# A two-step graph network on one core: the end of the P table's store, the moment its split is made, and who fetches two tiles of the first iteration

## The chip, the cores and the metric

The kernel runs on one core of a Trainium2 chip. The metric is the time of the whole program on the device, in microseconds; lower is better. The core has five engines that work at the same time and wait for each other by semaphores: TensorE (PE), VectorE (DVE), ScalarE (ACT), GpSimd (POOL) and SyncE (SP). DMAs are issued by SP, ACT and POOL; POOL issues the indirect ones, which gather rows by index.

## What is computed

3125 nodes with 128 channels, 53125 edges sorted by their target. The nodes are normalized, then two message steps follow, each

```
h = max(layernorm(x), 0)
repeat 2 times:
    m_ij = relu(concat(h[src], h[dst], edge_attr) @ We1 + be1) @ We2 + be2
    h    = h + segment_sum(m_ij, dst)
out = x + h + bias
```

The kernel splits We1 by rows: P = h @ We1[source rows] and Q = h @ We1[target rows] are made once per step for all nodes (25 tiles of 128 nodes). For an edge only the row P[src], the row Q[dst] and the 32 edge channels are then added. We2 is applied after the segment sum, to whole nodes.

## The kernel before

**Stages.** An opening stage normalizes x and makes P and Q of step 0; then come two steps of 26 iterations each, and one iteration treats U = 4 groups of 512 edges (TILES = 4 tiles of 128).

**Opening.** The 25 node tiles go in 7 batches (six of 4 tiles, the last of 1). For each batch PE makes the product (L565), ACT copies it from PSUM to `base_tab` (`stage_table`, L386), first for all of P, then for all of Q, and SP stores it to `p_tab` (L280) and to `q_tab` (L286). Between the stores of P and Q, SP loads the inputs of the groups 2 and 3. POOL may start to gather when all 7 batches of P have landed. When Q is staged, ACT writes the window numbers to PSUM (L420), then builds the picks of groups 0 and 1 (L448, L451), and only then makes the first of three bf16 parts of P (`part_first`, L392, 7 times, with `set_degrees`, L437, after the fourth). DVE makes the other two parts (`split`, L867, L869, L871) in the first iteration of step 0, spread over its four groups by `SPLIT_AT`. The three parts together hold P in bf16 pieces in the memory of the core (`p_parts`).

**One group.** PE makes the pre-activation from Q and the edge channels by a one-hot matrix called picks (`pre_activation`, L614); POOL has gathered the P rows of its tiles (`gath`, L346); DVE adds both (`add_gathered`, L916); ACT applies relu (L455); DVE has built the one-hot of the targets (`build_sum_onehot`, L902); PE sums the messages of a window of 64 nodes (`sum_messages`, L644, in step 0 also the degrees, L650), and DVE adds them to `msgT` (`add_messages`).

**Rows fetched by PE.** In the groups 1 and 3 of an iteration the last of the four tiles isn't gathered by POOL. PE fetches its rows from `p_parts` by a one-hot product over all 25 node tiles (`fetch_rows`, L624), in two pieces of 12 and 13 matmuls: the pieces of u = 0, 1 serve group 1, those of u = 2, 3 group 3. For that PE spreads the source numbers of both tiles over the partitions (`spread_ids`, L632), DVE builds a one-hot in four pieces (`build_src_onehot`, L886) and afterwards adds up the three parts of the result (`join_rows`, L893). Before the change the first iteration of step 0 has none of this: POOL gathers all 16 tiles (`whole`), and semaphores are set ahead by hand.

**What sets the order.** Every engine runs its instructions in the order of the program; the order of the opening and of the loop is written out by hand. Each step's loop also updates one node tile per iteration from the fourth on (L689, L690).

## Time and profile before

| | us |
|---|---|
| median of 3 runs | 967.01 (966.97 to 967.8) |
| the profiled execution itself | 967.03 |
| its span, first to last instruction | 965.2 |
| PE busy | 908.4 (94%) |
| POOL busy | 708.6 (73%) |
| DVE busy | 567.4 (59%) |
| ACT busy | 436.2 (45%) |

Times in the timeline count from the first instruction; "idle before" tells how long an engine had nothing to do before an instruction and what released it.

### The profile page before, as it was taken

The numbers are of one execution on the slowest core, as the hardware profiler recorded it, in microseconds if no ns is written. First come the engines' busy times: TensorE is split into PE (matmuls) and PEld (weight loads), VectorE is DVE, ScalarE is ACT, GpSimd is POOL, SyncE is SP. The second block draws the span as 40 slices with busy tenths as digits, with TensorE's granted clock in tenths as the row PEclk, the third lists the DMA queues.
The fourth block names the chain that finished last, engine by engine and source line by source line (L and its number), as shares of the span: only waits on it lengthen the run. The fifth ranks groups of instructions, "written<-read, shape, count | busy, mean of one in ns | idle before, by whom it ended". The sixth has DMA issues, their size and how long they took to land.

```text
span 965.2 us, 25649 instructions
## 1 busy us (share of the span) xinstructions
PE 908.4 (94%) x6711; PEld 705.5 (73%) x6711; DVE 567.4 (59%) x1279; ACT 436.2 (45%) x785; POOL 708.6 (73%) x756
## 2 busy tenths in 40 slices
PE   5499999999999999999999899999999999999997
PEld 5377777777777777777767677777777777777776
DVE  7365566666666566666555555655655656555554
ACT  4644435434444354354344444444444544444443
POOL 6677777777777777767737777777777777777774
PEclk9679999999999999999989999999999999999998
DMA  6534444444444444444433444444434444444442
GB/s 178 152 100 110 115 106 119 111 111 115 112 114 108 112 114 113 108 113 111 112 80 103 108 107 111 107 111 106 114 103 113 107 111 107 113 104 115 104 112 59
DMA packets 118534, 106.85 MB, mean 111 GB/s; under 512 B 53686, under 2 KB 86844, under 8 KB 118508
## 3 DMA queue, kind: packets, MB, share of 16 engines
q0 software_dynamic: 23392, 47.95, 20.3%
q1 hardware_dynamic: 82492, 52.75, 20.2%
q10 hardware_dynamic: 12624, 5.84, 2.1%
q8 instruction: 12, 0.20, 0.1%
q14 instruction: 14, 0.11, 0.0%
HBM read 98.24 MB, written 8.19 MB: 110 GB/s over the span
## 4 chain that ended last, share of the span: by engine, by line
PE 48%; DMA 30%; POOL 9%; issue 6%; DVE 4%; ACT 1%; SPq 0%; POOLq 0%; DVEq 0%; ACTq 0%
PE bank L624 22%; DMA gath<-p_tab,src_idx 22%; PE bank L614 10%; PE bank L644 9%; POOL gath L346 9%; DMA src_idx<-src_groups 8%; PE bank L650 2%; DVE act_in L916 2%; PE bank L689 1%; PE bank L690 1%; PE bank L565 1%; PE bank L632 1%; SPq L249 0%; DVE rest L867 0%; POOL norm L333 0%
## 5 line engine op out<-in xcount | busy, mean ns | idle before, releaser
L346 POOL DMA_INDIRECT gath<-p_tab,src_idx x731 | 692.3, 947 | 244.1 <-issue 191.0
L455 ACT ACTIVATE act_in<-act_in 128x512 f32<-128x512 f32 x208 | 129.9, 625 | 278.4 <-DVE act_in L916 276.0
L624 PE MATMUL bank<-p_parts,src_onehot 128*128 128x384 bf16 x1275 | 229.2, 331 | 7.3 <-DVE gath L893 4.6
L614 PEld LDWEIGHTS bank<-rhs,lhs 97*128 97x128 f32 x1664 | 216.7, 195 | 23.8 <-issue 8.0
L614 PE MATMUL bank<-rhs,lhs 97*128 97x128 f32 x1664 | 224.0, 278 | 8.8 <-DVE act_in L916 7.0
L916 DVE TENSOR_TENSOR act_in<-bank,gath 128x512 f32<-128x512 f32 x208 | 142.3, 684 | 151.8 <-DMA gath<-p_tab,src_idx 115.3
L624 PE MATMUL bank<-p_parts,hT 128*128 128x384 bf16 x1250 | 224.7, 331 | 2.3 <-DVE gath L893 1.4
L644 PE MATMUL bank<-onehot,act_in 128*128 128x64 f32 x1664 | 210.7, 270 | 1.4 <-DVE msgT L930 0.7
L644 PEld LDWEIGHTS bank<-onehot,act_in 128*128 128x128 f32 x1664 | 204.3, 193 | 1.8 <-issue 1.7
L448 ACT ACTIVATE lhs<-dst_rows,window_neg 64x512 f32<-64x512 int32 x208 | 147.6, 709 | 84.8 <-DVE tile_out L966 72.0
L624 PEld LDWEIGHTS bank<-p_parts,src_onehot 128*128 128x128 bf16 x1275 | 121.1, 100 | 84.7 <-issue 7.6
L624 PEld LDWEIGHTS bank<-p_parts,hT 128*128 128x128 bf16 x1250 | 118.6, 100 | 77.4 <-issue 5.7
L451 ACT ACTIVATE lhs<-lhs 64x512 f32<-64x512 f32 x208 | 131.0, 630 | 6.6
L886 DVE TENSOR_TENSOR src_onehot<-bank,node_ids 128x1536 bf16<-128x1536 bf16 x102 | 100.7, 987 | 51.6 <-PE bank L632 43.4
L886 DVE TENSOR_TENSOR hT<-bank,node_ids 128x1536 bf16<-128x1536 bf16 x100 | 97.8, 978 | 0.0
L902 DVE TENSOR_TENSOR onehot<-rel,bank 128x256 f32<-128x256 f32 x208 | 84.7, 407 | 16.1 <-ACT deg_one L437 16.1
L893 DVE TENSOR_REDUCE gath<-bank 128x128 f32<-128x384 f32 x101 | 55.8, 552 | 51.1 <-PE bank L624 47.7
L930 DVE TENSOR_TENSOR msgT<-msgT,bank 128x64 f32 x208 | 43.8, 211 | 55.6 <-PE bank L644 27.8
L483 ACT ACTIVATE p_parts<-tile_out 128x128 f32 (+1 forms) x23 | 7.1, 310 | 133.1 <-DVE tile_out L953 127.5
L928 DVE TENSOR_TENSOR deg_one<-deg_one,bank 1x64 f32 x104 | 21.3, 204 | 47.3 <-DVE gath L893 43.2
L650 PE MATMUL bank<-onehot,ones 128*1 128x64 bf16 x416 | 29.1, 191 | 0.0
L693 PE MATMUL bank<-w,msg_tile 128*128 128x128 f32 x46 | 11.0, 321 | 17.9 <-ACT msg_tile L462 12.3
(87 smaller groups left out, 302.4 us busy)
## 6 DMA issues: line engine op xcount, KB each, us to landing
dst_rows<-dst_row SPq DMA_DIRECT2D x208, 128.0 KB
lhs<-edge_t SPq DMA_DIRECT2D x208, 64.0 KB
gath<-p_tab,src_idx POOLq DMA_INDIRECT x731
rhs<-q_tab SPq DMA_DIRECT2D x208, 32.0 KB
src_idx<-src_groups SPq DMA_DIRECT2D x208, 2.0 KB
p_tab<-base_tab SPq DMA_DIRECT2D x6, 256.0 KB, 2.3
q_tab<-base_tab SPq DMA_DIRECT2D x6, 256.0 KB, 3.7
p_tab<-tile_out ACTq DMA_DIRECT2D x23, 64.0 KB
```

The source lines that it names most:

```text
L346: nc.gpsimd.indirect_dma_start(gath[:, u, j, :], None, p_tab[s], bass.IndirectOffsetOnAxis(ap=src_idx[:, u, j:j + 1], axis=0)).then_inc(ga ...
L448: nc.scalar.activation(picks, dst_rows[:, u, :], ACT.Abs, bias=window_neg[:, bass.ds(k, 1)]).then_inc(dst_far_ready, 1)
L451: nc.scalar.activation(picks, picks, ACT.Relu, bias=1.0, scale=-1.0).then_inc(picks_built, 1)
L455: nc.scalar.activation(act_in[:, u, :, :], act_in[:, u, :, :], ACT.Relu).then_inc(relu_done, 1)
L614: last = nc.tensor.matmul(bank[PRE_BANK[u]][:, j * C:(j + 1) * C], lhs[:, u, j * P:(j + 1) * P], rhs[:, u, :], start=True, stop=True)
L624: last = nc.tensor.matmul(fetched, src_onehots[u // SPREAD][:, t, :], p_parts[s][:, t, :, :].rearrange("p k c -> p (k c)"), start=(t == 0) ...
L644: last = nc.tensor.matmul(m[:, 0:WINDOW], act_in[:, u, j, :], onehot[:, u, j, :], start=(j == 0), stop=(j == TILES - 1))
L650: last = nc.tensor.matmul(m[0:1, WINDOW:2 * WINDOW], ones[:, :].bitcast(bf16)[:, 1:2], half, start=(j == 0), stop=(j == TILES - 1))
L886: nc.vector.tensor_tensor(src_onehots[u // SPREAD][:, t0:t1, :], src_ids[u // SPREAD].unsqueeze(1).to_broadcast([P, t1 - t0, P]), node_ids ...
L893: nc.vector.tensor_reduce(gath[:, PE_GROUPS[f], TILES - 1, :], fetched.rearrange("p (k c) -> p c k", k=PARTS), AX.X, ALU.add).then_inc(row ...
L902: nc.vector.tensor_tensor(onehot[:, u, :, :], rel[:, bass.ds(k, 1), :].rearrange("p g j -> p (g j)").unsqueeze(2) .to_broadcast([P, TILES, ...
L916: nc.vector.tensor_tensor(act_in[:, u, :, :].rearrange("p j c -> p (j c)"), bank[PRE_BANK[u]][:, :], gath[:, u, :, :].rearrange("p j c -> ...
```

## The change

1. SP stores only the first five batches of P; the last two (`BY_ACT`) are issued from ACT's queue, right after ACT has staged P.
2. ACT makes the first bf16 part of each batch of P in the loop that stages Q, one after the other, and converts the source numbers (`fetch_ids`) before it. Before, both came after the picks of groups 0 and 1.
3. DVE splits batches 0 to 3 before the first iteration and 4 to 6 within its first two groups. It no longer waits for the degrees there; that wait stands before the first use of them.
4. The first iteration fetches its two tiles on PE as all later ones do: PE spreads the numbers, DVE builds four pieces of one-hot and joins twice, PE does 50 more fetch matmuls, and POOL gathers 14 tiles, not 16. In this iteration the fetch of a group stands after its pre-activation on PE, and the second piece waits for all seven batches of the split (`PARTS_FOR`).

```diff
+BY_ACT = (5, 6)
-SPLIT_AT = [range(0, 2), range(2, 4), range(4, 6), range(6, 7)]
+SPLIT_AT = [range(4, 6), range(6, 7), range(0), range(0)]
+PARTS_FOR = [3, 7]
@@ SP @@
             for b, (t0, n) in enumerate(BATCHES):
+                if b in BY_ACT:
+                    continue
                 sp.wait_ge(p_staged, b + 1)
                 sp.dma_start(p_v[0][:, t0:t0 + n, :], base_tab[:, t0:t0 + n, 0, :]).then_inc(p_stored[0], 16)
@@ POOL @@
-                        windowed_group(s, 0, u, s == 0, whole=s == 0)
+                        windowed_group(s, 0, u, s == 0)
@@ ACT @@
+            for b in BY_ACT:
+                t0, n = BATCHES[b]
+                act.wait_ge(p_staged, b + 1)
+                act.dma_start(p_v[0][:, t0:t0 + n, :], base_tab[:, t0:t0 + n, 0, :]).then_inc(p_stored[0], 16)
+            act.wait_ge(fetch_in, 16)
+            act.wait_ge(ident_ready, 1)
+            nc.scalar.activation(ident16[:, :], ident[:, :], ACT.Copy)
+            nc.scalar.activation(fetch_ids[:, :], fetch_src[:, :], ACT.Copy, bias=float(ID_BASE)
+                                 ).then_inc(fetch_ids_ready, 1)
+            act.wait_ge(p_staged, len(BATCHES))
             for b, (t0, n) in enumerate(BATCHES):
+                part_first(t0, n)
                 stage_table(b, t0, n, 1, q_prod, q_staged)
@@ PE, windowed_iteration @@
                     pre_activation(s, i, u, first and s == 0)
+                    if first and s == 0:
+                        if u < SPREAD:
+                            pe.wait_ge(parts_ready, PARTS_FOR[u])
+                        fetch_rows(s, i, u)
@@ DVE, windowed_iteration @@
-                    if opening:
-                        split_first(SPLIT_AT[u])
                     if u >= 1 or not first:
                         ...
                         add_gathered(s, seq, it, (u - 1) % U, opening)
+                    if opening:
+                        split_first(SPLIT_AT[u])
+                    if opening and u == 1:
+                        build_src_onehot(s, i, u + 1)
...
-                    elif u in PE_GROUPS and not opening:
+                    elif u in PE_GROUPS:
                         join_rows(s, i, PE_GROUPS.index(u))
@@ DVE, before the steps @@
-                dve.wait_ge(deg_ready, 1)
...
-                dve.sem_inc(rows_joined, FETCHES)
-                dve.sem_inc(src_onehot_ready, U)
+                split_first(range(0, 4))
+                build_src_onehot(0, 0, 0)
```

How this moves instructions is shown at three places. First ACT, from the end of P's staging on. Before, the six large copies of Q follow at once:

```order
L386 ACTIVATE base_tab<-bank 128x4x128 [waits p_prod]
L386 ACTIVATE base_tab<-bank 128x128 [waits p_prod]
L386 ACTIVATE base_tab<-bank 128x4x128 [waits q_prod] x6
L386 ACTIVATE base_tab<-bank 128x128 [waits q_prod]
L420 ACTIVATE bank<-window_ids 128x64 [waits q_staged]
```

Now two stores and the two conversions stand ahead of them, and a copy to `p_parts` stands ahead of each:

```order
L389 ACTIVATE base_tab<-bank 128x128 [waits p_prod]
L423 DMA p_tab<-base_tab 128x4x128 [waits p_staged]
L423 DMA p_tab<-base_tab 128x128 [waits p_staged]
L426 ACTIVATE ident<-ident 128x128 [waits ident_ready,fetch_in]
L427 ACTIVATE fetch_ids<-fetch_src 128x54
L395 ACTIVATE p_parts<-base_tab 128x4x128 [waits p_staged]
L389 ACTIVATE base_tab<-bank 128x4x128 [waits q_prod]
L395 ACTIVATE p_parts<-base_tab 128x4x128
L389 ACTIVATE base_tab<-bank 128x4x128 [waits q_prod]
```

The window numbers, for which DVE and PE wait, have moved behind 14 copies in place of 7. Second DVE, from its first work after the opening on (a split is the three rows `rest`, `p_parts`, `p_parts`). Before, the degrees stand in its first wait:

```order
L902 TENSOR_TENSOR onehot<-rel,bank 128x256 [waits q_prod,msg_zero,pool_norm_done,deg_ready,ids_placed,ids_ready]
L867 TENSOR_TENSOR rest<-base_tab,p_parts 128x512 [waits first_parts]
L869 TENSOR_SCALAR p_parts<-rest 128x4x128 [waits split_link]
L871 TENSOR_TENSOR p_parts<-rest,p_parts 128x4x128 [waits split_link]
```

Now the splits come first and without that wait; after the fourth follow pieces of one-hot for the fetch:

```order
L872 TENSOR_TENSOR rest<-base_tab,p_parts 128x512 [waits parts_ready,first_parts]
L874 TENSOR_SCALAR p_parts<-rest 128x4x128 [waits split_link]
L876 TENSOR_TENSOR p_parts<-rest,p_parts 128x4x128 [waits split_link]
L892 TENSOR_TENSOR src_onehot<-bank,node_ids 128x1536 [waits src_spread]
L892 TENSOR_TENSOR src_onehot<-bank,node_ids 128x1664
L908 TENSOR_TENSOR onehot<-rel,bank 128x256
L872 TENSOR_TENSOR rest<-base_tab,p_parts 128x512 [waits parts_ready,first_parts]
```

Third PE, from the fold of the weights on. Before, the pre-activations of groups 0 and 1 follow it, and then the wait for the first sum of DVE:

```order
L588 MATMUL bank<-w1sd,be_col 1x256
L614 MATMUL bank<-rhs,lhs 128x128 [waits picks_built,window_in0]
L614 MATMUL bank<-rhs,lhs 128x128 x3
L614 MATMUL bank<-rhs,lhs 128x128 [waits picks_built,window_in1]
L614 MATMUL bank<-rhs,lhs 128x128 x3
L614 MATMUL bank<-rhs,lhs 128x128 [waits sum_done,picks_built,window_in2]
```

Now the numbers are spread first, and a piece of the fetch stands behind each pre-activation:

```order
L592 MATMUL bank<-w1sd,be_col 1x256
L636 MATMUL bank<-ident,fetch_ids 128x128 [waits fetch_ids_ready]
L636 MATMUL bank<-ident,fetch_ids 128x128
L618 MATMUL bank<-rhs,lhs 128x128 [waits picks_built,window_in0]
L618 MATMUL bank<-rhs,lhs 128x128 x3
L628 MATMUL bank<-p_parts,src_onehot 128x384 [waits src_onehot_ready,parts_ready]
L628 MATMUL bank<-p_parts,src_onehot 128x384 x11
L618 MATMUL bank<-rhs,lhs 128x128 [waits picks_built,window_in1]
L618 MATMUL bank<-rhs,lhs 128x128 x3
L628 MATMUL bank<-p_parts,src_onehot 128x384 [waits src_onehot_ready,parts_ready]
L628 MATMUL bank<-p_parts,src_onehot 128x384 x12
```

PE's second piece of the fetch now stands ahead of the pre-activation of group 2, and waits for the whole split.

## Rows read from the trace of the kernel before

**Rows 1.** Busy time by stretch: us; then PE, PEld, DVE, ACT, POOL busy (count), clock, DMA

```profile
55.00:60.00 5.00, 5.00 (x26) 3.12 (x26) 3.20 (x7) 2.55 (x5) 3.78 (x5) 0.61 0.40 102
...
300.00:350.00 50.00, 50.00 (x394) 38.87 (x392) 31.93 (x76) 23.34 (x45) 37.81 (x41) 1.00 0.44 113
```

**Rows 2.** Timeline of PE in an iteration of step 0: start, us, engine, line

```profile
310.53 2.12 PE L624 MATMUL bank<-p_parts,hT 128*128 128x384 bf16 x12
312.49 1.06 PE L614 MATMUL bank<-rhs,lhs 97*128 97x128 f32 x8
313.39 1.00 PE L644 MATMUL bank<-onehot,act_in 128*128 128x64 f32 x8
...
314.53 0.70 PE L689 MATMUL bank<-w,msg_tile 128*128 128x256 f32 x2
```

**Rows 3.** Timeline: group 64's last gather, and DVE's sum that uses it

```profile
314.40 0.95 POOL L346 DMA_INDIRECT gath<-p_tab,src_idx  x1 [0.30 <-DVE act_in L916]
...
324.07 0.67 DVE L916 TENSOR_TENSOR act_in<-bank,gath 128x512 f32<-128x512 f32 x1
```

**Rows 4.** Waits at the change of step, 450 to 520: us in total, times, longest

```profile
POOL gath L346 <- DMA p_tab<-tail_out: 12.1, 1, 12.1
```

**Rows 5.** Timeline of the opening, ACT's engine and its DMA issues (ACTq)

```profile
0.72 1.67 ACTq L402 DMA_DIRECT2D x_sb<-x  x3
...
20.55 0.77 ACT L386 ACTIVATE base_tab<-bank 128x512 f32<-128x512 f32 x2 [0.24 <-PE bank L565]
...
28.56 0.23 ACT L420 ACTIVATE bank<-window_ids 128x64 f32<-128x64 f32 x1
...
33.07 2.17 ACT L392 ACTIVATE p_parts<-base_tab 128x512 bf16<-128x512 f32 x4
```

**Rows 6.** Timeline of the opening: SP's stores of P, and POOL's first gather

```profile
13.49 8.64 SPq L280 DMA_DIRECT2D p_tab<-base_tab  x7
...
26.42 1.16 POOL L346 DMA_INDIRECT gath<-p_tab,src_idx  x1 [6.67 <-DMA p_tab<-base_tab]
```

**Rows 7.** DMA issues, 0 to 60: KB each, median us to landing

```profile
p_tab<-base_tab SPq DMA_DIRECT2D x1, 64.0 KB, 3.9
```

**Rows 8.** Timeline of the first iteration, DVE

```profile
38.32 0.42 DVE L902 TENSOR_TENSOR onehot<-rel,bank 128x256 f32<-128x256 f32 x1 [16.08 <-ACT deg_one L437]
38.66 0.68 DVE L867 TENSOR_TENSOR rest<-base_tab,p_parts 128x512 f32<-128x512 f32 x1
...
40.64 0.69 DVE L867 TENSOR_TENSOR rest<-base_tab,p_parts 128x512 f32<-128x512 f32 x1
...
42.44 0.41 DVE L902 TENSOR_TENSOR onehot<-rel,bank 128x256 f32<-128x256 f32 x1
...
51.25 0.68 DVE L916 TENSOR_TENSOR act_in<-bank,gath 128x512 f32<-128x512 f32 x1
...
52.18 0.28 DVE L867 TENSOR_TENSOR rest<-base_tab,p_parts 128x128 f32<-128x128 f32 x1
...
53.09 0.68 DVE L916 TENSOR_TENSOR act_in<-bank,gath 128x512 f32<-128x512 f32 x1
...
53.69 0.95 DVE L886 TENSOR_TENSOR src_onehot<-bank,node_ids 128x1536 bf16<-128x1536 bf16 x1
```

**Rows 9.** Timeline of PE from its first pre-activations into the second iteration

```profile
37.05 3.78 PE L614 MATMUL bank<-rhs,lhs 97*128 97x128 f32 x16 [1.87 <-DMA rhs<-q_tab]
47.37 2.05 PE L614 MATMUL bank<-rhs,lhs 97*128 97x128 f32 x8 [6.53 <-DVE act_in L916]
...
55.95 3.56 PE L624 MATMUL bank<-p_parts,src_onehot 128*128 128x384 bf16 x12
...
61.38 2.29 PE L624 MATMUL bank<-p_parts,src_onehot 128*128 128x384 bf16 x13
```

**Rows 10.** Busy time by stretch, a pause of PE in step 1 and what follows

```profile
533.40:536.80 3.40, 1.43 (x11) 0.91 (x10) 2.13 (x4) 1.87 (x3) 2.79 (x3) 1.00 0.38 101
536.80:540.20 3.40, 3.40 (x15) 2.50 (x13) 3.16 (x7) 1.10 (x2) 2.48 (x4) 0.50 0.33 86
```

More of the change, by code:

```diff
@@ L215, in rows_before @@
         def rows_before(s, i, u):
-            first = s == 0 and isinstance(i, int) and i == 0
             closed = u >= SPREAD and (s > 0 or (isinstance(i, int) and i == ITERS))
-            return by_dma[u] * (s * ITERS + i) + (TILES - by_dma[u]) * ((not first) + closed)
+            return by_dma[u] * (s * ITERS + i) + (TILES - by_dma[u]) * closed
         def outside_flag(eng):
@@ L511, in _ @@
                     build_picks(0, 0, u, True)
-                act.wait_ge(p_staged, len(BATCHES))
                 copy_turned()
-                for t0, n in BATCHES[:4]:
-                    part_first(t0, n)
                 set_degrees()
-                for t0, n in BATCHES[4:]:
-                    part_first(t0, n)
                 copy_folded()
-                act.wait_ge(ident_ready, 1)
-                act.wait_ge(fetch_in, 16)
-                nc.scalar.activation(ident16[:, :], ident[:, :], ACT.Copy)
-                nc.scalar.activation(fetch_ids[:, :], fetch_src[:, :], ACT.Copy, bias=float(ID_BASE)
-                                     ).then_inc(fetch_ids_ready, 1)
                 for s in range(STEPS):
@@ L620, in fetch_rows @@
                 pe.wait_ge(src_onehot_ready, U * (s * ITERS + i) + u + 1)
-                if u % SPREAD == 0:
+                if u % SPREAD == 0 and not (isinstance(i, int) and s == 0 and i == 0 and u == 0):
                     pe.wait_ge(rows_joined, FETCHES * (s * ITERS + i) + u // SPREAD)
@@ L703, in windowed_iteration @@
                         pe.wait_ge(src_onehot_ready, U * (s * ITERS + i) + U)
-                        if first and s == 0:
-                            pe.wait_ge(fetch_ids_ready, 1)
                         spread_ids(i + 1)
@@ L748, in _ @@
             with pe.If(flag == 0):
-                pe.sem_inc(src_spread, 1)
-                pe.sem_inc(rows_fetched, U)
                 fold_w2()
+                pe.wait_ge(fetch_ids_ready, 1)
+                spread_ids(0)
                 for s in range(STEPS):
@@ L759, in _ @@
                     if s == 0:
-                        pe.wait_ge(parts_ready, len(BATCHES))
                         pe.wait_ge(fold_ready, 3)
@@ L883, in build_src_onehot @@
                     dve.wait_ge(src_spread, s * ITERS + i + 1)
-                dve.wait_ge(rows_fetched, U * (s * ITERS + i) + u - U + 1)
+                if not (isinstance(i, int) and s == 0 and i == 0):
+                    dve.wait_ge(rows_fetched, U * (s * ITERS + i) + u - U + 1)
                 t0, t1 = FETCH[u]
@@ L976, in windowed_iteration @@
                             dve.sem_inc(src_onehot_ready, U - SPREAD)
-                    elif u < U - 1 and not opening and not (first and u + 1 < SPREAD):
+                    elif u < U - 1 and not (opening and u == 1) and not (first and s > 0 and u + 1 < SPREAD):
                         build_src_onehot(s, i, u + 1)
                     build_sum_onehot(s, i, u, opening)
-                    if opening:
-                        split_first(SPLIT_AT[u])
                     if u >= 1 or not first:
@@ L992, in windowed_iteration @@
                         dve.sem_inc(rows_joined, 1)
-                    elif u in PE_GROUPS and not opening:
+                    elif u in PE_GROUPS:
                         join_rows(s, i, PE_GROUPS.index(u))
+                    if opening and u == 3:
+                        dve.wait_ge(deg_ready, 1)
                     if u >= 3 or not first:
```

## The prediction

> **What bounds the kernel now.** I read the busy times by stretch first, then the timelines of PE, POOL and DVE, and the waits at the change of step.
>
> In step 0 PE has no free time: 50.00 of 50 us between 300 and 350, at clock 1.00 [rows 1]. POOL is close behind, since one gather takes 0.95 + 0.30 = 1.25 us and an iteration has 14, so 17.5 us. But POOL isn't late anywhere in that step: the last gather of group 64 is issued at 314.40 and ends at 315.35, while DVE first uses its rows at 324.07, 8.7 us later [rows 3]. The reader is to see in this that the end of step 0 is the start of PE's unbroken work plus a fixed sum, and that gathers could come up to about 8 us later, or earlier, without a trace. Step 1 begins with POOL, which waits 12.1 us for the last P rows of step 0 to be stored [rows 4]. Those rows are made after PE's last sums. So a shift of PE's steady work in step 0 goes through to the end of the program one for one, and nothing else in the opening does.
>
> When does this steady work begin? Iteration 1 starts on PE with its first fetch at 55.95, still at the lower clock for most of it (0.61 on the mean of 55 to 60) [rows 1, 9]. To compare starts at one clock I go back from the second fetch, at 61.38: a fetch of 12 matmuls takes 312.49 - 310.53 = 1.96 us at the upper clock, a pre-activation 0.90, a sum with its degrees 1.14 [rows 2]. 61.38 - 4.00 = **57.4** is when iteration 1 would have started at full clock.
>
> Before that PE mostly waits: it has done two pre-activations from 37.05 on (3.78 us), then sits 6.53 us until DVE's first sum at 46.5 [rows 9]. DVE in its turn sat 16.08 us, last of all for the degrees, and starts at 38.32 [rows 8]. The change fills both holes.
>
> **ACT's part.** The stores: three issues on ACT took 1.67 us, 0.56 each [rows 5], so two hold ACT for 1.1 us. ACT is free at 21.3 (20.55 + 0.77) and was idle then until PE's first copy of Q, so part of this lies in a hole. SP had issued its seven by 22.13 (13.49 + 8.64), POOL's first gather came at 26.42, and the last small store took 3.9 us to land [rows 6, 7]. What is late is the landing, not the issue: with ACT the two stores go out at about the same time (21.2 to 22.4), and SP is merely free 1 us sooner for its loads, which then share the DMA engines with them. The landing moves by -1 to +1 us; both ends lie within POOL's 8 us, so this part costs and brings 0.
>
> The Trainium skill (Trainium Kernel Development and Optimization, Key Constraints) says that DMAs of all issuing engines run on the same DMA engines and that several issuers only save issue time. By that rule too the landing wouldn't come sooner; the trace doesn't show ACT and SP storing together.
>
> The loop with Q: four copies to `p_parts` took 2.17 us, 0.54 each [rows 5]; I take the same for the copies out of PSUM. After the stores (22.4) come two small conversions, about 0.2 each as the 0.23 of the window numbers, then 12 large and 2 small copies: 12 x 0.54 + 2 x 0.2 = 6.9. That makes 29.7 for the end of Q and about 29.9 for the window numbers, 1.1 later than before (28.56 + 0.23 = 28.79). DVE then starts its splits at about **30.0** in place of 38.66, where it had also built a one-hot. Bounds: 29.4 if ACT overlaps more of the stores, 30.8 if the PSUM copies take 0.60 each.
>
> Q's last store and the window loads behind it move by about as much, but each copy of Q is now spaced by 1.1 us rather than pressed together, so the first pre-activation comes near 37 as before. It has no say: the fetch behind it needs DVE's one-hot at 38.7. The 2.9 us of `set_degrees` are needed only by the first add of messages, over 15 us later: 0.
>
> **DVE up to the whole split.** From 30.0: a split with another behind it takes 40.64 - 38.66 = 1.98, one with other work behind 42.44 - 40.64 = 1.80 [rows 8]. Batches 0 to 3: 3 x 1.98 + 1.80 = 7.7, so 37.7. Two pieces of one-hot, 0.95 or less each [rows 8], 1.9: 39.6. The sum's one-hot, 38.66 - 38.32 = 0.34: 40.0. Batches 4 and 5, 3.8: 43.8. One-hot and first sum, 52.18 - 51.25 = 0.93: 44.7. Batch 6, 53.09 - 52.18 = 0.91: **45.6**. The first sum begins about 2.5 us earlier than the old one at 46.5.
>
> **PE.** Spreading is done before 37. Pre-activation 0, then the first fetch from about 38.7 at the lower clock (twice 1.96 = 3.9) to 42.6, pre-activation 1 (1.8) to 44.4. Then PE waits some 1.2 us for the whole split. From 45.6 on it has work without a gap: fetch of 13 (13/12 x 1.96 = 2.12), pre-activation (0.90), fetch of 12 (1.96), sum (1.14), two short transposes (two of 128 columns against twelve of 384: 0.11), pre-activation (0.90), fetch of 13 (2.12), sum (1.14): 10.4 us at full clock, with semaphores 10.5. Nothing of DVE is late behind this: a join takes less than the pre-activation that covers it; if that cover were gone it would cost under 1 us.
>
> At full clock throughout, iteration 1 would start at 56.1, which is 1.3 us earlier than 57.4. But what is the clock? After the wait for the split PE may be at the lower level. In step 1 a stretch with PE busy 1.43 of 3.40 us was followed by one at 0.50 [rows 10]; the new wait of 1.2 us at 44.4 is of this kind, if shorter. The piece of 13 at the lower clock costs 2.1 more: **58.2, which is +0.8 us**. If the pre-activation behind it is slow as well, 0.9 more: +1.7. I take +0.8, since rows 9 and 10 show both levels to be near.
>
> The Trainium skill (TensorE: Matmul & The Clock Gate, HAM oscillation) says that waits between bursts of matmuls can send the clock down, so that each burst starts slow. By that rule the sum is +0.8 or +1.7 rather than -1.3; rows 10 agree with it for a longer pause.
>
> POOL loses two gathers, 2.5 us, off the path [rows 3].
>
> **The rivals.**
> *Clock and ACT both late (slower).* The place is PE's wait between pre-activation 1 and the second piece. If ACT's loop takes 0.60 per copy, the split is whole at 46.4 instead of 45.6; the wait then is 2 us, as long as PE's pause of 3.40 - 1.43 in [rows 10], after which the clock did fall. Price: 0.8 + 2.1 + 0.9 at the lower clock against -1.3, so +2.5: 969.5. It decides from a wait of about 2 us on. For it speaks that PE was half idle in such a stretch; against it, that the 3.9 us of fetch ahead of the wait are dense.
> *The clock is up and stays up (faster).* The fetch from 38.7 on is dense work, and the clock is high before 45.6 and survives the wait. With ACT at its lower bound (-0.6): -1.3 to -1.9, and -0.4 more if the first fetch was quick already; 965.3. Against it: before the change the clock stayed down through 3.78 us of pre-activations and everything up to 58.9 (a mean of 0.61 over 55 to 60 is 1.1 us at 1.00 and the rest at 0.50 [rows 1]).
> *POOL counts after all (faster).* If gathers set the end of step 0, two of them less are 2.5 us: 964.5. Rows 3 speak against it, and full PE in rows 1.
> *The stores on ACT do nothing.* That is in the forecast: 0 us, and it gives the same 967.8.
>
> **How the numbers follow.** The profiled execution took 967.03 us, the median of the runs is 967.01, so both are one. Forecast: 967.03 + 0.8 = **967.8**, chance 0.57, with a range of its own of 966.3 to 968.9. Slower rival 969.5: 0.25. Clock stays up, 965.3: 0.13. POOL, 964.5: 0.05. A measurement of this kernel can tell about 0.2%, or 1.9 us, from no change. Faster by more than that (under 965.1): POOL and half of the clock's case, some 0.13. Slower by more (over 968.9): the slower rival, 0.25. Within: 0.62. The range from 964.5 to 970.0 takes in both rivals and leaves about 0.15 out, mostly above, where PE and DVE may each lose a little more.
>
> **What would show it.** DVE's first split near 30.0; the last part of the split near 45.6; POOL's first gather within 1 us of 26.4; PE's second fetch starting at about 45.7, with LDWEIGHTS or matmuls of 384 columns at 0.32 us each if the clock is low and 0.16 if it is high; iteration 1 starting at about 58.2 counted at full clock; step 0's iterations unchanged at PE 50.00 of 50. I am wrong if the splits start much later than 31, if a wait stands on PE in iteration 0 beyond the one at 44.4, if iteration 1 starts before 56 or after 60, or if the shift at iteration 1 isn't found again at POOL's first gather of step 1.

## The result and the profile after

| | before | after |
|---|---|---|
| median of 20 runs each, us | 966.50 (965.29 to 967.88) | 968.96 (966.33 to 971.07) |
| ratio, 95% interval | | 1.0028 (1.0022 to 1.0034) |
| the profiled execution, us | 967.03 | 970.98 |
| its span | 965.2 | 966.9 |
| time outside the span, in it | 1.83 | 4.08 |

The change makes the kernel 2.5 us slower. The forecast was 967.8, which is +0.8 against the profiled execution before; 968.96 lies within the range of 964.5 to 970.0 and just above the forecast's own range, which ended at 968.9. Every run also lists the span of its core, so the +2.5 us can be taken apart without a profile:

| median over runs | time | span | time less span |
|---|---|---|---|
| before (35 runs of the first experiments) | 966.44 | 964.60 | 1.89 (1.79 to 1.97) |
| after (20 runs) | 968.96 | 965.00 | 4.00 (3.51 to 4.44) |

Some 2.1 of the 2.5 us lie outside the span, where the prediction had no term at all. The span itself grew by 0.4 us, which is little beside its scatter from run to run: 963.1 to 967.4 before and 962.4 to 967.2 after. The profiled execution after, with 966.9, is one of the longest.

The page of the kernel after, its span and busy times, engine PE first:

```profile
span 966.9 us, 25755 instructions
...
PE 917.5 (95%) x6763; PEld 709.1 (73%) x6763; DVE 572.9 (59%) x1285; ACT 435.9 (45%) x785; POOL 705.7 (73%) x754
...
PEclk9799999999999999999979999999999999999998
```

PE does 9.1 us more (917.5 against 908.4), and that work fits into the hole it had in the opening. PE's timeline there, against [rows 9] (columns: start, us, engine, line, operation, count, idle before and its releaser):

```profile
36.70 2.07 PE L618 MATMUL bank<-rhs,lhs 97*128 97x128 f32 x8 [0.42 <-DMA rhs<-q_tab]
38.98 3.86 PE L628 MATMUL bank<-p_parts,src_onehot 128*128 128x384 bf16 x12 [0.20 <-DVE src_onehot L892]
42.67 1.06 PE L618 MATMUL bank<-rhs,lhs 97*128 97x128 f32 x8
45.68 3.96 PE L628 MATMUL bank<-p_parts,src_onehot 128*128 128x384 bf16 x13 [1.95 <-DVE p_parts L876]
49.48 1.06 PE L618 MATMUL bank<-rhs,lhs 97*128 97x128 f32 x8
50.38 2.11 PE L628 MATMUL bank<-p_parts,hT 128*128 128x384 bf16 x12
...
57.80 2.12 PE L628 MATMUL bank<-p_parts,src_onehot 128*128 128x384 bf16 x12
...
61.79 1.47 PE L628 MATMUL bank<-p_parts,src_onehot 128*128 128x384 bf16 x8
```

The wait for the whole split stands at 45.68, as forecast, with 1.95 us in place of 1.2. The same in the busy times by stretch (us; PE, PEld, DVE, ACT, POOL busy with counts; clock, DMA share, GB/s), against [rows 1]:

```profile
40.00:45.00 5.00, 3.73 (x18) 2.15 (x16) 4.75 (x10) 0.18 (x1) 3.82 (x4) 0.74 0.38 105
45.00:50.00 5.00, 4.32 (x18) 2.49 (x19) 1.75 (x4) 1.70 (x3) 3.78 (x4) 0.66 0.42 123
50.00:55.00 5.00, 5.00 (x42) 3.97 (x42) 4.07 (x7) 2.71 (x5) 2.60 (x3) 1.00 0.25 68
...
300.00:350.00 50.00, 50.00 (x391) 38.83 (x389) 32.03 (x77) 22.92 (x44) 37.81 (x41) 1.00 0.44 112
```

The clock rose while PE did the first piece (the pre-activation behind it takes 1.06, not 2.07), and fell after the wait (3.96 for 13 matmuls, 2.29 at the upper level). From 49.4 on it is up, and iteration 1 starts at 57.80 at full clock: +0.4 against 57.4 (57.38 unrounded). The steady iterations are as before, 50.00 of 50. DVE, against [rows 8]:

```profile
30.14 0.69 DVE L872 TENSOR_TENSOR rest<-base_tab,p_parts 128x512 f32<-128x512 f32 x1 [7.40 <-ACT bank L434]
...
37.88 1.88 DVE L892 TENSOR_TENSOR src_onehot<-bank,node_ids 128x1536 bf16<-128x1536 bf16 x2
...
45.33 0.29 DVE L876 TENSOR_TENSOR p_parts<-rest,p_parts 128x128 bf16<-128x128 f32 x1
```

The first split starts at 30.14 and the last part is done at 45.33 + 0.29 = 45.62; forecast were 30.0 and 45.6. ACT, against [rows 5]:

```profile
21.05 0.77 ACT L389 ACTIVATE base_tab<-bank 128x512 f32<-128x512 f32 x2 [0.24 <-PE bank L569]
21.68 1.23 ACTq L423 DMA_DIRECT2D p_tab<-base_tab  x2
23.01 0.31 ACT L426 ACTIVATE ident<-ident 128x128 bf16<-128x128 f32 x1 [1.20 <-issue]
...
29.88 0.23 ACT L434 ACTIVATE bank<-window_ids 128x64 f32<-128x64 f32 x1
```

ACT's last copy of P starts at 21.05 here, at 20.55 in [rows 5]. Nothing of the change stands ahead of it, and over all fourteen profiles it scatters from 19.86 to 21.05. Counted from it, iteration 1 starts after 36.75 us, and after 57.38 - 20.55 = 36.83 before the change. So the +0.4 at iteration 1 is this execution's late opening; the change itself gives -0.1 there.

POOL's first gather, against [rows 6], is the one mark of the opening outside its bound:

```profile
28.01 1.16 POOL L349 DMA_INDIRECT gath<-p_tab,src_idx  x1 [7.76 <-DMA p_tab<-base_tab]
```

Behind iteration 1 the shift doesn't stay the same. At the change of step I compare DVE's last `act_in` of step 0 (the sum of pre-activation and gathered rows), PE's last sum of step 0, DVE's last addition to `msgT`, the first tail product (PE's product with `msgT` for the last nodes) and POOL's first gather of step 1. Before:

```profile
491.86 0.69 DVE L916 TENSOR_TENSOR act_in<-bank,gath 128x512 f32<-128x512 f32 x1 [0.45 <-PE bank L614]
...
495.16 0.28 PE L650 MATMUL bank<-onehot,ones 128*1 128x64 bf16 x4
...
495.71 0.20 DVE L930 TENSOR_TENSOR msgT<-msgT,bank 128x64 f32 x1
...
495.96 0.49 PE L679 MATMUL bank<-w,msgT 128*128 128x128 f32 x2 [0.53 <-DVE msgT L930]
...
500.88 0.94 POOL L346 DMA_INDIRECT gath<-p_tab,src_idx  x1 [12.11 <-DMA p_tab<-tail_out]
```

and after:

```profile
492.27 0.69 DVE L922 TENSOR_TENSOR act_in<-bank,gath 128x512 f32<-128x512 f32 x1 [0.46 <-PE bank L618]
...
495.57 0.28 PE L654 MATMUL bank<-onehot,ones 128*1 128x64 bf16 x4
...
496.46 0.22 DVE L936 TENSOR_TENSOR msgT<-msgT,bank 128x64 f32 x1 [0.27 <-issue]
...
496.74 0.80 PE L683 MATMUL bank<-w,msgT 128*128 128x128 f32 x2 [0.89 <-DVE msgT L936]
...
502.89 0.94 POOL L349 DMA_INDIRECT gath<-p_tab,src_idx  x1 [13.68 <-DMA p_tab<-tail_out]
```

Up to 495 the shift is +0.41, that of iteration 1. Then the wait for DVE's last addition is 0.36 longer: DVE itself stands idle for 0.27 us ahead of it, and no wait that the profile shows explains this (`issue`). After that the tail products run at the lower clock (0.80 for two where before had 0.49), which takes 502.89 - 496.74 = 6.15 us in place of 500.88 - 495.96 = 4.92. Together the shift is +2.0 at POOL's gather. In these two executions the books close: +0.41 (iteration 1) + 0.36 + 1.23 (change of step) - 0.3 (step 1: 464.0 against 464.3) + 2.25 (outside the span) = +3.95, and 970.98 - 967.03 = 3.95. Of these terms the first is the late opening, and the lower clock at the change of step is also found in a kernel without the change, as shown below.

### The profile page after: what moved, and what is told of

The parts are those of the page before. It is cut to its first block, busy times and chain, and to the rows that moved or that the text cites. A ratio compares the mean times of both kernels' runs of the same rounds, so it can differ in the third digit from the quotient of the medians.

```text
span 966.9 us, 25755 instructions
## 1 busy us (share of the span) xinstructions
PE 917.5 (95%) x6763; PEld 709.1 (73%) x6763; DVE 572.9 (59%) x1285; ACT 435.9 (45%) x785; POOL 705.7 (73%) x754
## 4 chain that ended last, share of the span: by engine, by line
PE 49%; DMA 28%; POOL 11%; issue 7%; DVE 3%; ACT 1%; SPq 1%; POOLq 0%; ACTq 0%; DVEq 0%
PE bank L628 22%; DMA gath<-p_tab,src_idx 19%; POOL gath L349 11%; PE bank L618 10%; PE bank L648 9%; DMA src_idx<-src_groups 9%; PE bank L654 2%; PE bank L693 1%; PE bank L694 1%; DVE act_in L922 1%; PE bank L569 1%; PE bank L636 1%; SPq L250 0%; ACT base_tab L389 0%; DVE rest L872 0%
## 5 line engine op out<-in xcount | busy, mean ns | idle before, releaser
L628 PE MATMUL bank<-p_parts,src_onehot 128*128 128x384 bf16 x1300 | 235.0, 333 | 8.3 <-DVE gath L899 3.3
L628 PE MATMUL bank<-p_parts,hT 128*128 128x384 bf16 x1275 | 229.0, 331 | 3.3 <-DVE gath L899 2.6
L618 PEld LDWEIGHTS bank<-rhs,lhs 97*128 97x128 f32 x1664 | 214.0, 192 | 14.6 <-issue 0.8
L618 PE MATMUL bank<-rhs,lhs 97*128 97x128 f32 x1664 | 220.9, 276 | 0.4 <-DMA rhs<-q_tab 0.4
L628 PEld LDWEIGHTS bank<-p_parts,src_onehot 128*128 128x128 bf16 x1300 | 123.7, 101 | 88.7 <-issue 9.1
```

Of the source, the lines that this page charges most:

```text
L618: last = nc.tensor.matmul(bank[PRE_BANK[u]][:, j * C:(j + 1) * C], lhs[:, u, j * P:(j + 1) * P], rhs[:, u, :], start=True, stop=True)
L628: last = nc.tensor.matmul(fetched, src_onehots[u // SPREAD][:, t, :], p_parts[s][:, t, :, :].rearrange("p k c -> p (k c)"), start=(t == 0) ...
```

## The experiments

The runs were made on three chips, one per group of four; each group has its own runs of the kernel before (medians 966.44, 967.56 and 966.57 us), and ratios are against these. A ratio's interval is the 95% one. "PE matmuls in the program" counts them as the code lists them, both branches of PE together; each also has a weight load.

### What is paid outside the span

**The kernel before again**, with no edit at all, to see what two copies of one program differ by.

> The kernel before, unchanged. It is there to learn how much of each run's time lies outside its span. In the profiled executions that was 967.03 - 965.2 = 1.8 us before the change and 970.98 - 966.9 = 4.1 us after it. Theory L (most of the 2.5 us lies outside the span, in the start or end of the program): here every run has about 1.8 us outside, and spans of 964 to 966. Theory I (the loss lies inside the iterations): the time outside varies by itself and is about 4 us in some runs here too, and the spans are some 2 us shorter than the 965.0 of the changed kernel.

Measured: 0.9997 (0.9988 to 1.0006), span 965.0, outside 1.85 us. Differences under 0.1% are not told apart by this many runs, but the time outside the span scatters by less than 0.2 us here (1.79 to 1.97) and is a far sharper measure.

**Unused code in PE's program.** The kernel before with 50 fetch matmuls in the branch for unordered edges, which is never taken:

```diff
@@ PE @@
             with pe.Else():
+                for _ in range(2):
+                    for t in range(NODE_TILES):
+                        nc.tensor.matmul(bank[5][:, 0:PARTS * C], src_onehots[0][:, t, :], ...)
                 fold_w2()
```

> The kernel before with 50 fetch matmuls more in PE's branch for unordered edges, which is never taken: the program is longer by what the change adds to PE, and executes what it did. Theory L, if it is the length of PE's program that counts: about 4 us outside the span and +2 us against before, span unchanged. Theory I, or L by another engine's program or by the order of code: time and span as before, within 0.1%.

Measured: 1.0016 (1.0007 to 1.0024), span 964.55 as before, outside **3.52** (3.10 to 3.94) in place of 1.89. Code that never runs costs 1.6 us, somewhat less than the 2 us of my theory and than the 2.1 us that the change lost there.

**Unused code in DVE's program.** 100 instructions in DVE's untaken branch:

```diff
@@ DVE @@
             with dve.Else():
+                for k in range(100):
+                    nc.vector.tensor_tensor(rest[:, k % BATCH, :], ...)
                 dve.wait_ge(all_nodes_ready, 1)
```

> The kernel before with 100 unused instructions in DVE's branch for unordered edges, about as many as the unused ones on PE (50 matmuls with their weight loads). Theory L for PE alone: 1.85 us outside the span, time as before. If it is the length of the whole program that counts: 3 to 4 us outside, time about +1.5 us as with PE's unused code.

Measured: 1.0002 (0.9993 to 1.0011), outside 1.87. About as many instructions more on DVE cost nothing, so it isn't the size of the program as a whole.

**Half of the unused matmuls** (`range(1)` for `range(2)` in the second experiment's edit):

```diff
-                for _ in range(2):
+                for _ in range(1):
                     for t in range(NODE_TILES):
```

> The kernel before with 25 unused fetch matmuls in TensorE's branch that is never taken, half of what the second experiment had. Nothing that is executed changes. Theory A (every instruction of TensorE's program costs a little outside the span): 1.87 + (3.52 - 1.87) / 2 = 2.7 us outside the span, ratio 1.0008. Theory B (there is a length up to which nothing is paid, and the kernel before lies below it): either 1.87 us as before, or 3.5 us as with 50 matmuls, and not 2.7.

Measured: 0.9991 (0.9982 to 1.0001), outside 1.86. Theory A is out: 25 more matmuls cost nothing, 50 cost 1.6 us. There is a step between them.

**PE's untaken branch left out**, in the kernel before and in the changed one. The computation of unordered edges is missing in both; for the edges given here all is computed.

```diff
@@ PE @@
             with pe.Else():
                 fold_w2()
-                pe.wait_ge(fold_ready, 3)
-                for s in range(STEPS):
-                    with pe.Fori(0, GROUPS) as g:
-                        general_group(s, g)
...
```

> The kernel before with TensorE's branch for unordered edges (never taken here) left out. Nothing that is executed changes. Theory A (every instruction costs): the time outside the span falls below 1.87 us, by about as much as the branch has instructions; ratio under 1. Theory B (a length up to which nothing is paid): 1.87 us stays, ratio 1.000.

> The changed kernel with TensorE's branch for unordered edges (never taken here) left out; what is executed is the change as it is. If the extra time outside the span comes from the length of TensorE's program alone, it falls from 4.0 to 1.87 us, and what is left is the change's effect inside the span, 965.0 - 964.6 = +0.4 us, ratio 1.0004 (the forecast's term of +0.8 us would be 1.0008). If the ratio stays at 1.0028, the time lost has another cause.

Measured: before 0.9995 (0.9986 to 1.0005), outside 1.88; after **1.0000 (0.9988 to 1.0012)**, outside 1.87, span 964.65 against 964.70. With the branch gone the changed kernel is as fast as the one before. All of the measurable loss was outside the span; inside, the change is worth 0 within 1.2 us. The numbers in order, with the kernels of the second part below:

| kernel | PE matmuls in the program | time less span |
|---|---|---|
| before, short | 948 | 1.88 |
| after, short | 1000 | 1.87 |
| after, stores on SP and wait by batch, short | 1000 | 1.87 |
| before | 1072 | 1.85 to 1.89 |
| split early, without the fetch | 1072 | 1.87 |
| before + 25 | 1097 | 1.86 |
| before + 50 | 1122 | 3.52 |
| after | 1124 | 4.00 |
| after, stores on SP | 1124 | 3.60 |
| after, wait by batch | 1124 | 3.88 |
| after, both | 1124 | 3.63 |

What is done in that time no record shows, as it lies outside the first and last instruction. Each profile also counts the packets that bring instructions during the span; on one of the two queues they are 12 before and 13 after, but also 12 with the 50 unused matmuls (3.52 us) and 13 in the kernel with the early split and no fetch (1.87 us), so they don't tell the two kinds apart. The Trainium skill (Runtime: NRT & Kernel Launch, Instruction fetch mechanics) says that an engine fetches its instructions in blocks of 256, and that TensorE holds 2048 of them. A step between two lengths agrees with blocks; that a block is what is paid for, no run here shows. Nor do these lengths tell whether it is the length that counts or where the program's end falls.

### What is paid and gained inside it

**P's stores back to SP.** The changed kernel, with only its first part undone:

```diff
-BY_ACT = (5, 6)
+BY_ACT = ()
```

> The changed kernel with all seven stores of P on SP's queue again. My theory: the stores on ACT bring nothing to the span and hold ACT for some 1.4 us ahead of Q (issues 21.68 to 22.91, next copy at 23.01), so DVE's first split comes about 1 us earlier, at 29.1, and iteration 1 on PE too: about 0.7 to 1.0 us faster than the changed kernel in the span. Rival: SP frees its loads too late, Q's stores and the first pre-activation become late and nothing is won; the time is that of the changed kernel within 0.3 us. POOL's first gather should come at 26.5, not 28.0.

Measured: 1.0015 (1.0006 to 1.0023), span 964.3, outside 3.60. The span is 0.7 us shorter than the changed kernel's, as expected, but the interval of the time is 0.8 us to either side here and 0.6 us in the changed kernel. In the profile DVE's first split comes at 29.20, which is 8.91 us behind ACT's last copy of P at 20.29, against 9.09 after the change (30.14 - 21.05). So the stores hold back the split by 0.2 us, not by 1; the rest is the earlier opening. POOL's first gather came at 25.93. **The stores alone**, put on ACT in the kernel before:

```diff
+BY_ACT = (5, 6)
@@ SP @@
             for b, (t0, n) in enumerate(BATCHES):
+                if b in BY_ACT:
+                    continue
@@ ACT @@
+            for b in BY_ACT:
+                t0, n = BATCHES[b]
+                act.wait_ge(p_staged, b + 1)
+                act.dma_start(p_v[0][:, t0:t0 + n, :], ...).then_inc(p_stored[0], 16)
```

> The kernel before with one part of the change alone: the stores of P's last two batches issued by ScalarE. The prediction's step: landing -1 to +1 us, covered by GpSimd's 8 us, so 0. Rival: in the changed kernel GpSimd's first gather came 1.6 us later than before, and 2.1 later than with the stores on SyncE; that is covered too. But ScalarE itself is held for up to 1.1 us by the issues, and in the kernel before the degrees, for which VectorE waits last before its first sum, stand behind its copies: then iteration 1 and the span move by +0.5 to +1.0 us, ratio 1.0005 to 1.001.

Measured: 0.9996 (0.9986 to 1.0007), span 963.85 against 964.70, outside 1.86. The rival of +0.5 to +1.0 fell. ACT's timeline shows why:

```profile
19.96 0.77 ACT L389 ACTIVATE base_tab<-bank 128x512 f32<-128x512 f32 x2 [0.24 <-PE bank L572]
20.59 1.23 ACTq L423 DMA_DIRECT2D p_tab<-base_tab  x2
22.59 0.60 ACT L389 ACTIVATE base_tab<-bank 128x512 f32<-128x512 f32 x1 [1.87 <-PE bank L572]
```

Both issues end at 21.82, inside the hole in which ACT waits for PE's first product of Q; from the last copy of P to the first of Q it is 2.63 us, as before (23.18 - 20.55). What does move is the landing. From ACT's last copy of P to POOL's first gather it takes 5.87 us before, 5.6 to 6.2 in all nine other profiles with SP's stores, and 6.7 to 8.0 in the four with ACT's (6.96 after, 28.01 - 21.05). The stores on ACT land about 1 us later. The small one took 4.9 us from issue to landing after and 4.8 in this kernel, in place of 3.9, while SP already issues its loads (from 21.07 after, from 22.18 before). That these loads slow it is likely, but no run shows it alone. By the Trainium skill (Trainium Kernel Development and Optimization, Key Constraints) several issuers save issue time only; the traces agree that nothing lands sooner, and here it is later. POOL's slack covers it.

The profile of the first of the two, with SP's stores, shows the clock's part. In it PE waits as long for the split as after the change, yet the clock stays up. ACT's last copy of P, the wait and the piece behind it, and the busy times of the stretches around:

```profile
20.29 0.77 ACT L389 ACTIVATE base_tab<-bank 128x512 f32<-128x512 f32 x2 [0.24 <-PE bank L569]
...
44.76 2.29 PE L628 MATMUL bank<-p_parts,src_onehot 128*128 128x384 bf16 x13 [1.96 <-DVE p_parts L876]
...
55.20 2.12 PE L628 MATMUL bank<-p_parts,src_onehot 128*128 128x384 bf16 x12
```

```profile
40.00:45.00 5.00, 3.04 (x20) 1.99 (x18) 4.72 (x11) 1.05 (x2) 3.41 (x4) 0.93 0.41 107
45.00:50.00 5.00, 5.00 (x36) 3.57 (x35) 3.45 (x7) 1.16 (x3) 3.59 (x4) 1.00 0.46 126
```

And in the short version of the changed kernel, which runs the same instructions in the same order, the first piece was slow throughout, the wait 1.01 us, and the clock up behind it:

```profile
19.97 0.77 ACT L389 ACTIVATE base_tab<-bank 128x512 f32<-128x512 f32 x2 [0.24 <-PE bank L569]
...
41.69 1.92 PE L618 MATMUL bank<-rhs,lhs 97*128 97x128 f32 x8
44.61 2.29 PE L628 MATMUL bank<-p_parts,src_onehot 128*128 128x384 bf16 x13 [1.01 <-DVE p_parts L867]
...
55.05 2.12 PE L628 MATMUL bank<-p_parts,src_onehot 128*128 128x384 bf16 x12
```

So iteration 1 started at 57.80, 55.20 and 55.05 in three executions with the wait in the same place. A part of these differences is the opening: counted from ACT's last copy of P (21.05, 20.29 and 19.97) it is 36.75, 34.91 and 35.08 us. The clock behind the wait is thus worth 1.7 to 1.8 us, as the piece of 13 says too, with 3.80 us in place of 2.12. The Trainium skill (TensorE: Matmul & The Clock Gate, HAM oscillation) says that waits between bursts can bring the clock down; one trace of three agrees, two don't.

The short version starts iteration 1 57.38 - 55.05 = 2.3 us ahead of the kernel before, and only a part of this arrives. PE and POOL in it at the change of step:

```profile
492.82 0.28 PE L654 MATMUL bank<-onehot,ones 128*1 128x64 bf16 x4
494.00 0.73 PE L683 MATMUL bank<-w,msgT 128*128 128x128 f32 x2 [0.89 <-DVE msgT L927]
...
500.08 0.94 POOL L349 DMA_INDIRECT gath<-p_tab,src_idx  x1 [13.65 <-DMA p_tab<-tail_out]
```

The last sum is 495.16 - 492.82 = 2.34 us earlier than before, the gather 0.80. The tail products run at the lower clock here too. From DVE's last `act_in` of step 0 to the gather it is 10.2 to 10.6 us in the changed kernel, its short version and the one with SP's stores, where the clock is down at the first tail product or falls behind it. It is 8.9 to 9.0 us in the kernel before and in all its variants but one, with the clock up; the one is its short version, with 9.7 us, where the clock falls behind the first tail product though nothing is changed in what runs. In the three versions with the wait by batch, which follow, it is 9.4 us with the clock up, and in the one without the fetch 9.4 us with the clock down. So the low clock there isn't the change's alone.

**The wait, batch by batch.** The changed kernel, where the second piece of the fetch waits for each batch of the split just ahead of its own matmuls, not for all seven:

```diff
-PARTS_FOR = [3, 7]
@@ PE, fetch_rows @@
                 for t in range(*FETCH[u]):
+                    if isinstance(i, int) and s == 0 and i == 0 and u < SPREAD and (t % BATCH == 0 or t == FETCH[u][0]):
+                        pe.wait_ge(parts_ready, t // BATCH + 1)
@@ PE, windowed_iteration @@
-                        if u < SPREAD:
-                            pe.wait_ge(parts_ready, PARTS_FOR[u])
```

> The changed kernel, but PE's second piece of the first fetch waits for each batch of the split where it needs it, not for all seven ahead of it. My theory: the hole of 1.95 us on PE ahead of this piece shrinks to under 0.5 us, no stretch of low clock follows, only one of 13 matmuls is late, and the first full-clock start of iteration 1 comes 1.5 to 3 us earlier: 966 to 967.5. Rival: the 13 matmuls are now spread over the splits, PE's clock stays low over all of them and the last still waits for batch 6: under 0.5 us won.

Measured: 0.9989 (0.9980 to 0.9998), a median of 965.40, span 961.5 against 964.6, outside 3.88. It is faster than the 966 to 967.5 expected. PE's timeline, and DVE's last `act_in` of step 0:

```profile
42.82 2.12 PE L629 MATMUL bank<-p_parts,src_onehot 128*128 128x384 bf16 x12
45.18 0.34 PE L629 MATMUL bank<-p_parts,src_onehot 128*128 128x384 bf16 x1 [0.25 <-issue]
...
54.02 2.12 PE L629 MATMUL bank<-p_parts,src_onehot 128*128 128x384 bf16 x12
...
488.50 0.69 DVE L921 TENSOR_TENSOR act_in<-bank,gath 128x512 f32<-128x512 f32 x1 [0.46 <-PE bank L617]
```

Twelve of the thirteen run before the last batch is split, and one waits 0.25 us. The wait of 1.95 us is gone, and the clock stays up behind it, here and in the two versions that follow: iteration 1 at 54.02, 3.4 us before 57.4, and 3.1 us less span. That the clock stays up because the wait is gone isn't shown, as it stayed up with the wait in two profiles of three. Counted from ACT's last copy of P (20.55), iteration 1 starts after 33.47 us; against the 34.91 and 35.08 above, where the clock was up too, the missing wait alone brings 1.4 to 1.6 us. **Both edits together**, stores on SP and the wait by batch, and the same **without PE's untaken branch** (unordered edges left out, as above):

```diff
-BY_ACT = (5, 6)
+BY_ACT = ()
-PARTS_FOR = [3, 7]
@@ PE, fetch_rows @@
+                        pe.wait_ge(parts_ready, t // BATCH + 1)
...
```

> The changed kernel with both edits: PE waits batch by batch, and SP stores all of P. If the two are independent, the span is that of the one with batch waits (961.5) less the 0.7 that the stores on SP gave: 960.8, and with the 3.6 to 4.0 us outside the span 964.5 to 964.8. Rival: with PE's hole closed, the first pre-activation (released by Q's loads) sets iteration 0, and SP's later loads take the 0.7 back: 961.5 and 965.3.

```diff
             with pe.Else():
                 fold_w2()
-                pe.wait_ge(fold_ready, 3)
-                for s in range(STEPS):
-                    with pe.Fori(0, GROUPS) as g:
-                        general_group(s, g)
...
```

> The same, with PE's code for unordered edges left out; these inputs never take it, so the work executed is the same. PE's program is shorter by more than the change added. Theory L (the time outside the span follows the length of PE's program): outside about 1.8 us, span 960.8, time about 962.7. Rival (it follows what is executed, or the order of code in the opening): outside stays at 3.6 to 4.0 us, time as with both edits.

Measured: 0.9994 (0.9985 to 1.0003), span 963.2 against 965.7, outside 3.63. That is 2.5 us less span, where the wait by batch alone had 3.1: the stores on SP add nothing to it that can be seen, and the 0.7 us of the expectation didn't come. And without the branch **0.9977 (0.9968 to 0.9986)**, span 963.3, outside 1.87. The same instructions run in both. What the change does is thus worth 2.4 us of span, if PE doesn't wait for the whole split and SP stores all of P: 965.7 - 963.3. Of the complete kernels none beats the one before by more than 0.2%: the 1.8 us outside the span are paid as long as the branch stays and the first iteration is written out with 50 more matmuls.

**The split early, without the fetch.** Stores on SP, the split where the change puts it, but POOL gathers all 16 tiles of the first iteration as before, and PE and DVE do nothing of the fetch there (the edit in part; left out are waits and semaphores, set as in the kernel before, and DVE's one-hot and joins):

```diff
-BY_ACT = (5, 6)
+BY_ACT = ()
@@ POOL @@
-                        windowed_group(s, 0, u, s == 0)
+                        windowed_group(s, 0, u, s == 0, whole=s == 0)
@@ PE, windowed_iteration @@
-                    if first and s == 0:
-                        if u < SPREAD:
-                            pe.wait_ge(parts_ready, PARTS_FOR[u])
-                        fetch_rows(s, i, u)
...
```

> Only the early split: the three parts of P are made during and right after Q's stage as in the changed kernel, SP stores all of P, and iteration 0 gathers all 16 tiles on POOL without any fetch on PE. My theory: in step 0 PE is the bound and POOL has 6 to 9 us to spare, so the fetch of iteration 0 (8.2 us of PE) is worth less than it costs. DVE's parts are whole near 43.5, iteration 1 starts at 51 to 52.5 counted at full clock (57.4 before, 57.8 with the change), and POOL's slack becomes the bound at about 5 us: span 960 to 961, outside the span 1.8 us as PE's program has its old length, time 962 to 963. Rival (POOL counts): the two gathers more make POOL late, and the span stays above 963.

Measured: 0.9994 (0.9985 to 1.0003), span 964.8 against 965.7, outside 1.87. The expected span of 960 to 961 was missed, and the rival, that POOL counts, came true. PE enters iteration 1 at the lower clock, but early; DVE's last sum of step 0 then waits for a gather:

```profile
50.98 4.02 PE L628 MATMUL bank<-p_parts,src_onehot 128*128 128x384 bf16 x12
...
57.41 2.29 PE L628 MATMUL bank<-p_parts,src_onehot 128*128 128x384 bf16 x13
```

```profile
489.90 0.69 DVE L920 TENSOR_TENSOR act_in<-bank,gath 128x512 f32<-128x512 f32 x1 [2.23 <-DMA gath<-p_tab,src_idx]
```

Counted back from the second fetch as in the prediction, iteration 1 starts at 57.41 - 4.00 = 53.4, 4.0 us earlier than before. The last `act_in` of step 0 is only 491.86 - 489.90 = 2.0 us earlier: the other 2 are lost to the wait for the last gathers. POOL's slack in step 0 is a slack against PE's pace, and a start 4 us earlier uses it up at the end of the step. Where PE fetches two tiles in the first iteration POOL has 2.5 us less to do, and starts as early as 54.02 arrive in full (the last `act_in` of step 0 at 488.50, 3.36 earlier).

## Why the prediction came out as it did

- **What bounds step 0: right.** From the start of iteration 1 at full clock to the last `act_in` of step 0 it is 434.48 us before (491.86 - 57.38), 434.47 after (492.27 - 57.80), 434.48 in the short version (489.53 - 55.05) and in the batch-wise one (488.50 - 54.02).
- **DVE up to the whole split: right in its order, and in its times partly by luck.** 30.14 and 45.62 against 30.0 and 45.6. The opening as a whole ran 0.5 us later in this execution (ACT's last copy of P at 21.05, not 20.55), and ACT's loop was shorter than costed by about as much: one copy and one part took 1.00 together, not 1.08.
- **PE: mechanism right, sizes off by 0.4, or by 0.9 without the late opening.** The wait was forecast at 1.2 us with a slow pre-activation ahead of it; the clock rose before that, so the wait was 1.95. The piece of 13 took 3.80 (49.48 - 45.68), not 2.12 + 2.1 = 4.2. From there to iteration 1 the forecast has 0.90 + 1.96 + 1.14 + 0.11 + 0.90 + 2.12 + 1.14 = 8.3, and it took 57.80 - 49.48 = 8.32. Sum: 57.8 for a forecast of 58.2. Counted from ACT's last copy of P it is 36.75 for a forecast of 58.2 - 20.55 = 37.65, so the +0.8 of the forecast was -0.1 in this profile.
- **The rival "clock and ACT both late"** named 969.5, close to what was measured, and its condition of a wait of about 2 us came true. But ACT was not late, and the 2.5 us are not where it put them; that its time came close is luck. The rival "clock stays up" happened too, in two other profiles; its -1.3 to -1.9 at iteration 1 was -2.2 and -2.3, and counted from ACT's last copy of P -1.9 and -1.8.
- **"A shift goes through to the end one for one": wrong in size.** It does until 495 us. At POOL's first gather of step 1 it was +2.0 in place of +0.4, which is one of the signs that the prediction had named for being wrong. At the change of step PE's tail products lie on the path, and took 1.23 us more at the lower clock, which is no mark of the change alone. DVE's last addition came 0.36 later relative to PE in all six versions with the fetch in the first iteration (0.89 for 0.53 of wait) and not in the one without it; of what DVE does in its 0.27 us of idle time the profile shows nothing, so the cause stays open. Rows 10 showed a fall of the clock in step 1, but I costed it only in the opening.
- **"The profiled execution took 967.03 us, the median of the runs is 967.01, so both are one": this is the step that failed.** The forecast was 967.03 + 0.8, with what lies around the span taken over unchanged. I had 967.03 - 965.2 = 1.83 us in hand and gave it no thought. It became 4.00, and that is 2.1 of the 2.5 us. That 968.96 lies in the range all the same is luck: the range was made for the clock and ACT, and what filled it came from outside the span.
- **Stores on ACT: 0, right in its price.** The landing was put at -1 to +1; it is about +1, and POOL's first gather (28.01 for 26.4 +- 1) was outside the mark.
- **"POOL counts": no for this change**, as rows 3 said; yes for a start 4 us earlier with all 16 gathers. There the slack was used up at a shift of 2 us at the end of step 0, not at the 8 us read from group 64.

## What to carry to other kernels

Write down the time outside the span with each run, as time less span: in the kernel before it is steady to 0.2 us, so that it shows a cost of 1.6 us in a few runs where the total scatters by 2.6 (965.29 to 967.88). Peeling an iteration or writing a loop out lengthens an engine's program, and here 50 more matmuls cost 1.6 to 2.1 us, executed or not, where 25 more cost nothing. A wait put ahead of a burst for all of its inputs is better put ahead of the matmul that needs each: it was worth 2.2 to 3.5 us of span here (+0.4 to -3.1 us against the kernel before with ACT's stores, -0.3 to -2.5 with SP's, 0 to -2.4 in the short versions, of which the second has SP's stores). And what an earlier start gains is to be followed to every point at which another engine or another clock takes part, such as the change of step. And before two profiles are compared, a common early mark that no edit touches shows how far they stood apart from the start: here 1.2 us.

## What the runs showed that I had not expected

- The time outside the span was 1.85 to 1.89 us for programs with 948 to 1097 matmuls on PE, and 3.5 to 4.0 for 1122 and 1124, executed or not. 100 more instructions on DVE left it at 1.87. Where the step lies between 1097 and 1122, and why the kernels with 1124 give 3.60, 3.63, 3.88 and 4.00, stays open.
- After the same wait of 1.95 and 1.96 us the clock was at 0.50 once and at 1.00 once. In both PE had been busy without a gap for over 4 us ahead of the wait. (The busy times of 3.73 and 3.04 us between 40 and 45 say nothing on this, since the second stretch holds the whole wait and the first only 1.3 us of it.)
- Two stores issued by ACT, 1.23 us together, land about 1 us later than SP's, though their issue ends within 0.3 us of SP's (1.86 us after the start of ACT's last copy of P, 21.82 - 19.96, against 22.13 - 20.55 = 1.58).
